# Output norm on ScalarE with its table set named, two eight-bit conversions moved to GpSimd, and new orders in a decoder kernel

## The edit

The output norm is computed without the two-column sum and without the spreading matmuls. ScalarE reads bank 7 twice: once to scale by the gain and add bias times gain, once to add the bias and square. One matmul with a 128x128 matrix of two blocks of ones both sums the squares and writes the sum into all 64 rows. ScalarE takes the logarithm and then the exponential with factor -0.5 in place in the bank, and VectorE multiplies. The table set that holds both functions is named at the start, and again before the last tile's logarithm. GpSimd no longer squares or takes that power. GpSimd does the conversion of `x8` to `xqb` and of `w8` to `wbf`, which VectorE did. VectorE's reciprocal of the query sums is done for two position blocks at once, and the scaling of G for both batches at once. The written orders of all engines and of the DMA queue are new; the tile count, the shapes and all other functions stay.

```diff
+        pair_ones = sb("pair_ones", [P, P])
+        half_log = sb("half_log", [P, 1])
+        bo_g8 = sb("bo_g8", [P, 1])
...
+                ch.link(pool.tensor_scalar(g8[:], g8[:], float(C) ** 0.5, 1.0, ALU.mult, ALU.mult))
+                pool.tensor_tensor(bo_g8[:], bo2[:], g8[:], ALU.mult).then_inc(s.g8_ready, 1)
...
+            def dequant_item(k):                      # GpSimd; was on VectorE
+                pool.tensor_tensor(groups(wbf[0:n]), groups(w8[0:n]), spread(w_scale[0:n, k % 2], GX), ALU.mult
+                                   ).then_inc(s.w_quantized, 1)
...
+            def dequant_x(t):                         # GpSimd; was the second half of quantize_x on VectorE
+                pool.wait_ge(s.x_clipped, t + 1)
+                pool.tensor_tensor(groups(xqb[:, t]), groups(x8), spread(xk[2], GX), ALU.mult).then_inc(s.xq_ready, 1)
...
-            def square_y(t):
-                pool.tensor_tensor(Ysq, Ysb, Ysb, ALU.mult).then_inc(s.y_squared, 1)
-            def rsqrt_y(t):
-                pool.tensor_tensor(yrn.rearrange("p i b -> p (i b)"), yss.rearrange("p i b -> p (i b)"),
-                                   minus_half[:], ALU.pow).then_inc(s.y_rn, 1)
...
-                ch.link(dve.tensor_reduce(qsum[:, i], qfold[:, i % 2], X, ALU.add))
-                dve.reciprocal(qsum[:, i], qsum[:, i]).then_inc(s.q_rec_ready, 1)
+                dve.tensor_reduce(qsum[:, i], qfold[:, i % 2], X, ALU.add).then_inc(s.q_summed, 1)
+            def invert_q(f, h):
+                dve.wait_ge(s.q_summed, 4 * f + 2 * h + 2)
+                dve.reciprocal(qsum[:, 2 * h:2 * h + 2], qsum[:, 2 * h:2 * h + 2]).then_inc(s.q_rec_ready, 1)
...
-            def clamp_ss(t):
-                dve.tensor_scalar(yss.rearrange("p i b -> p (i b)"), bank[7][:, 0:2 * NT], 1e-24, None, ALU.max
-                                  ).then_inc(s.y_ss, 1)
             def norm_y(t):
-                dve.scalar_tensor_tensor(out=Ysb, in0=Ysb, scalar=g8[:, 0:1], in1=bank[7][:],
-                                         op0=ALU.mult, op1=ALU.mult).then_inc(s.y_normed, 1)
+                dve.wait_ge(s.y_rn, t + 1)
+                dve.scalar_tensor_tensor(out=Ysb, in0=bank[7][:], scalar=1e12, in1=Ysb,
+                                         op0=ALU.min, op1=ALU.mult).then_inc(s.y_normed, 1)
...
+            act.preload_act_table_set("natural_log_exp_and_others")
...
-                act.activation(Ysb, bank[7][:], ACT.Identity, bias=bo2[:, 0:1]).then_inc(s.y_biased, 1)
+                act.activation(Ysb, bank[7][:], ACT.Identity, bias=bo_g8[:, 0:1], scale=g8[:, 0:1]).then_inc(s.y_biased, 1)
+            def square_y(t):
+                act.activation(Ysq, bank[7][:], ACT.Square, bias=bo2[:, 0:1]).then_inc(s.y_squared, 1)
+            def log_y(t):
+                act.wait_ge(s.y_summed, t + 1)
+                if t == T - 1:
+                    act.preload_act_table_set("natural_log_exp_and_others")
+                act.activation(bank[7][:], bank[7][:], ACT.Ln, scale=SS_SCALE).then_inc(s.y_log, 1)
+            def exp_y(t):
+                act.activation(bank[7][:], bank[7][:], ACT.Exp, bias=half_log[:], scale=-0.5).then_inc(s.y_rn, 1)
...
-            def sum_squares(t):
-                for i in range(NT):
-                    last = pe.matmul(bank[7][:, 2 * i:2 * i + 2], Ysq[:, P * i:P * i + P], halves[:],
-                                     start=True, stop=True)
-            def spread_rn(t):
-                for i in range(NT):
-                    for par in range(2):
-                        last = pe.matmul(bank[7][C * par:C * par + C, P * i:P * i + P],
-                                         yrn[:, i, par:par + 1].to_broadcast([P, C]), ident[:],
-                                         start=True, stop=True)
+            def wide_squares(t):
+                pe.wait_ge(s.y_biased, t + 1)
+                pe.wait_ge(s.y_squared, t + 1)
+                pe.matmul(bank[7][:], pair_ones[:], Ysq, start=True, stop=True).then_inc(s.y_summed, 1)
```

More of the change, by code:

```diff
@@ L466, in _ @@
             load_ctx(3)
-            transpose_item(3)
+            load_item(6)
             transpose_item(4)
-            load_item(6)
+            transpose_item(5)
+            load_item(7)
             load_ctx(4)
             load_ctx(5)
[L472 to L478, removed]
             load_item(8)
-            load_item(9)
             transpose_item(6)
             transpose_item(7)
-            load_ctx(9)
[L484 to L492, removed]
+            load_ctx(6)
+            transpose_x(0)
+            load_ctx(7)
+            load_item(9)
+            transpose_x(1)
+            transpose_item(8)
+            load_item(10)
+            load_ctx(8)
+            load_item(11)
+            transpose_item(9)
+            load_item(12)
+            transpose_item(10)
+            load_ctx(9)
             load_item(13)
             transpose_item(11)
+            load_ctx(10)
+            load_item(14)
+            load_ctx(11)
+            transpose_item(12)
+            load_item(15)
+            transpose_item(13)
+            transpose_item(14)
+            load_ctx(12)
             load_ctx(13)
[L496 to L499, removed]
+            transpose_item(15)
             load_ctx(14)
             load_ctx(15)
-            transpose_item(14)
-            transpose_item(15)
             transpose_x(2)
             transpose_x(3)
+            transpose_x(4)
             transpose_h(0, 0)
             transpose_h(0, 1)
-            transpose_x(4)
             transpose_x(5)
@@ L702, in _ @@
             shift_item(0)
-            for n in range(0, 5):
-                norm_scores(n)
+            norm_scores(0)
+            dequant_item(0)
+            norm_scores(1)
+            norm_scores(2)
+            norm_scores(3)
+            norm_scores(4)
             shift_aw(1)
             dequant_aw(0)
+            shift_item(1)
             norm_scores(5)
@@ L710, in _ @@
             norm_scores(6)
-            shift_item(1)
+            dequant_item(1)
+            shift_item(2)
             norm_scores(7)
-            shift_item(2)
+            dequant_item(2)
             shift_item(3)
+            shift_item(4)
+            dequant_item(3)
             dequant_aw(2)
-            shift_item(4)
+            shift_item(5)
             shift_aw(3)
@@ L761, in _ @@
             norm_p(2, 0, 0)
+            fold_p(2, 3)
             norm_p(2, 0, 1)
-            x1_rsqrt(4)
-            x2_rsqrt(0)
             norm_p(2, 1, 0)
             norm_p(2, 1, 1)
+            x2_rsqrt(0)
+            fold_p(3, 0)
+            x1_rsqrt(7)
             norm_p(2, 2, 0)
             norm_p(2, 2, 1)
-            fold_p(2, 3)
-            x1_rsqrt(5)
-            square_y(1)
-            fold_p(3, 0)
-            fold_p(3, 1)
-            norm_p(2, 3, 0)
-            norm_p(2, 3, 1)
-            rsqrt_y(1)
+            norm_p(2, 3, 0)
+            dequant_item(5)
+            norm_p(2, 3, 1)
+            x1_rsqrt(8)
+            shift_item(6)
+            add_y(1)
+            fold_p(3, 1)
+            fold_p(3, 2)
+            x1_rsqrt(9)
+            fold_p(3, 3)
+            shift_x(0)
+            x1_rsqrt(10)
             norm_p(3, 0, 0)
-            shift_x(0)
-            fold_p(3, 2)
-            add_y(1)
             norm_p(3, 0, 1)
-            fold_p(3, 3)
             norm_p(3, 1, 0)
             norm_p(3, 1, 1)
-            x1_rsqrt(6)
+            dequant_x(0)
             x2_rsqrt(1)
@@ L824, in _ @@
             x2_rsqrt(3)
+            fold_p(5, 2)
+            fold_p(5, 3)
+            shift_x(2)
+            shift_item(8)
+            fold_p(6, 0)
             norm_p(5, 2, 0)
             norm_p(5, 2, 1)
-            fold_p(5, 3)
-            fold_p(6, 0)
             norm_p(5, 3, 0)
-            shift_x(3)
-            norm_p(5, 3, 1)
-            shift_item(7)
-            square_y(4)
-            x1_rsqrt(11)
-            rsqrt_y(4)
-            fold_p(6, 1)
+            norm_p(5, 3, 1)
+            shift_item(9)
+            dequant_item(8)
+            dequant_x(2)
+            add_y(4)
+            x1_rsqrt(14)
+            fold_p(6, 1)
+            shift_x(3)
             fold_p(6, 2)
-            add_y(4)
-            x1_rsqrt(12)
             x2_rsqrt(4)
             norm_p(6, 0, 0)
-            fold_p(6, 3)
+            dequant_x(3)
             norm_p(6, 0, 1)
@@ L845, in _ @@
             norm_p(6, 1, 1)
+            fold_p(6, 3)
+            dequant_item(9)
+            shift_x(4)
             norm_p(6, 2, 0)
@@ L1388, in _ @@
             q_sum(0, 3)
-            k_max(2, 0, 0)
+            scale_g(0)
+            invert_q(0, 1)
+            k_max(2, 0, 1)
             q_max(1, 1)
             q_shift(1, 1)
-            k_max(2, 0, 1)
-            q_sum(1, 0)
+            k_max(2, 1, 0)
+            k_max(2, 1, 1)
+            x1_stats(4)
             q_max(1, 2)
             q_shift(1, 2)
-            k_max(2, 1, 0)
```

(350 more changed lines are left out.)

1660 lines of the change are left out of this document (783 added, 877 removed), and 62 rows, old and new, of the table transposed.

## The program it belongs to

```python
def attn(x):                       # softmax attention across the batch, at each position
    q = jnp.transpose(x, (2, 0, 1))
    prob = jax.nn.softmax(jnp.einsum('lnc,lmc->lnm', q, q) / C ** 0.5, axis=-1)
    return x + jnp.transpose(jnp.einsum('lnm,lmc->lnc', prob, q), (1, 2, 0))

def xattn(q, kv, Wq, Wk, Wv, Wo, bo, g):      # linear attention, 8 heads of 64
    qh = softmax over the head's channels (q Wq) * SCALE
    kh = softmax over the positions (kv Wk);  vh = kv Wv
    context = jnp.einsum('bhdn,bhen->bhde', kh, vh)
    out = jnp.einsum('bhde,bhdn->bhen', context, qh).reshape(b, HIDDEN, -1)
    out = jnp.einsum('bcn,oc->bon', out, Wo) + bo[None, :, None]
    norm = jnp.maximum(jnp.sqrt(jnp.sum(out * out, axis=1, keepdims=True)), 1e-12)
    return out / norm * g * np.sqrt(DIM)

def mx_linear(x, w):               # both operands rounded to 8 bits, one scale per 32 elements
    return jnp.einsum('bsh,oh->bso', mx_qdq(x), mx_qdq(w))

def ffn(x):
    return mx_linear(jax.nn.silu(mx_linear(x, w_gate)) * mx_linear(x, w_up), w_down)

x = layernorm(x + attn(x))         # x, ctx: (32, 64, 512) float32
x = layernorm(x + xattn(x, ctx, ...))
x = layernorm(x + ffn(x))          # FFN width 1376
```

## Baseline

| | before |
|---|---|
| measured, median of 3 | 690.81 us |
| the profiled execution | 688.46 us, span 686.7 us |
| TensorE (PE) matmul busy | 620.8 us, 90% |
| VectorE (DVE) busy | 592.1 us, 86% |
| GpSimd (POOL) busy | 494.1 us, 72% |
| ScalarE (ACT) busy | 447.3 us, 65% |
| chain that ended last | PE 43%, DVE 25%, POOL 12%, issue 11%, ACT 4% |

### Its profile

The page is one execution under the profiler, slowest core; times in us unless marked ns, Lnnn a source line. Parts: engine busy times, 40 slices in busy tenths (PEclk is TensorE's granted clock), DMA queues, the critical chain, the costliest instruction groups (busy, mean ns, idle before and its releaser), DMA issues.

```text
span 686.7 us, 13891 instructions
## 1 busy us (share of the span) xinstructions
PE 620.8 (90%) x5216; PEld 357.5 (52%) x5216; DVE 592.1 (86%) x897; ACT 447.3 (65%) x821; POOL 494.1 (72%) x632
## 2 busy tenths in 40 slices
PE   0738998899999999999999999999999998999983
PEld 0638987445455554545545545445455654444431
DVE  1757999899998999999999999999888569899992
ACT  3418664889687878868678777777777642345443
POOL 1522676789889879879978877887786747777773
PEclk9957999999999999999999999999999999999997
DMA  8992031000110020110002010000000003434544
GB/s 315 159 214 102 2 101 55 16 24 1 24 32 2 1 54 16 32 32 16 24 9 71 1 39 28 21 24 16 7 2 7 9 9 59 76 93 82 130 119 119
DMA packets 62466, 36.80 MB, mean 54 GB/s; under 512 B 44736, under 2 KB 52928, under 8 KB 62400
## 3 DMA queue, kind: packets, MB, share of 16 engines
q1 hardware_dynamic: 62400, 35.93, 21.9%
HBM read 21.82 MB, written 4.19 MB: 38 GB/s over the span
## 4 chain that ended last, share of the span: by engine, by line
PE 43%; DVE 25%; POOL 12%; issue 11%; ACT 4%; DMA 3%; SPq 1%; DVEq 0%; POOLq 0%; ACTq 0%
PE banks L2895 6%; PE banks L2815 5%; PE banks L2848 5%; PE banks L2858 5%; PE banks L2932 5%; PE banks L2825 4%; PE banks L2872 4%; PE banks L2783 3%; DVE big L1165 3%; POOL big L651 2%; DVE big L1171 2%; DMA big<-in_x_dram 2%; DVE banks L1254 2%; POOL big L643 2%; PE banks L2949 2%
## 5 line engine op out<-in xcount | busy, mean ns | idle before, releaser
L1938 ACT ACTIVATE big<-banks 128x512 f32<-128x512 f32 x288 | 159.6, 597 | 60.7 <-PE banks L2848 24.9
L651 POOL TENSOR_TENSOR big<-big 128x512 f32<-128x512 f32 x128 | 133.5, 1062 | 14.8 <-DVE big L1185 14.6
L1999 ACT ACTIVATE big<-banks,big 128x512 f32<-128x512 f32 x128 | 87.6, 690 | 41.9 <-DVE big L1165 41.2
L1165 DVE TENSOR_REDUCE big<-banks 128x1 f32<-128x512 f32 x128 | 82.7, 676 | 13.0 <-PE banks L2815 12.6
L643 POOL TENSOR_TENSOR big<-big 128x512 f32<-128x512 f32 x64 | 82.1, 1287 | 11.0 <-ACT big L2004 10.8
L1171 DVE TENSOR_REDUCE big<-banks 128x16 f32<-128x1024 f32 x64 | 77.1, 1205 | 5.4 <-PE banks L2825 5.1
L1176 DVE TENSOR_TENSOR big<-banks,big 128x1024 f32<-128x1024 f32 x64 | 78.1, 1220 | 2.0 <-PE banks L2858 0.3
L2848 PE MATMUL banks<-ident,big 128*128 128x128 f32 x512 | 73.9, 279 | 4.6 <-ACT big L1938 2.6
L2848 PEld LDWEIGHTS banks<-ident,big 128*128 128x128 f32 x512 | 56.0, 142 | 41.6 <-issue 22.5
L2858 PEld LDWEIGHTS banks<-ident,big 128*128 128x128 f32 x512 | 56.1, 142 | 39.2 <-issue 20.9
L2858 PE MATMUL banks<-ident,big 128*128 128x128 f32 x512 | 74.3, 280 | 0.6 <-ACT big L1938 0.5
(11 more groups left out here) (107 smaller groups left out, 1180.7 us busy)
## 6 DMA issues: line engine op xcount, KB each, us to landing
big<-in_x_dram SPq DMA_DIRECT2D x8, 1024.0 KB, 13.8
big<-in_ctx_dram SPq DMA_DIRECT2D x16, 256.0 KB, 2.7
out_dram<-big SPq DMA_DIRECT2D x16, 256.0 KB, 2.3
big<-in_L_ffn_w_down_dram SPq DMA_DIRECT2D x4, 688.0 KB, 10.6
big<-in_L_ffn_w_gate_dram SPq DMA_DIRECT2D x10, 256.0 KB, 2.8
big<-in_L_ffn_w_up_dram SPq DMA_DIRECT2D x10, 256.0 KB, 2.9
big<-big SPq DMA_TRANSPOSE x48, 2.6
wg_area<-in_L_xattn_Wq_dram SPq DMA_DIRECT2D x2, 128.0 KB, 10.9
```

The lines of the kernel that those rows point to most:

```text
L651: pool.tensor_tensor(e, e, r, ALU.mult).then_inc(s.p_ready, 1)
L1165: dve.tensor_reduce(kneg[:, par, i:i + 1], bank[par], X, ALU.max, negate=True).then_inc(s.k_max_ready, 1)
L1938: return act.activation(dst, src, ACT.Copy)
L1999: act.activation(EK[:, f % 2, par, i], bank[par], ACT.Exp, bias=kneg[:, par, i:i + 1], accum_out=ksum[:, f % 2, par, i:i + 1]).then_inc(s. ...
```

## Measured

Change in run time: -2.9%.

| | before | after |
|---|---|---|
| measured, median of 4 | 690.74 us | 671.16 us (669.72 to 672.73) |
| ratio | | 0.9713, 95% interval 0.968 to 0.9746 |
| span of the profiled execution | 686.7 us | 668.4 us |
| TensorE busy, and the rest of the span | 620.8, 65.9 us | 607.3, 61.1 us |
| VectorE, ScalarE, GpSimd busy | 592.1, 447.3, 494.1 us | 558.9, 474.1, 479.0 us |

The account below looks back on a forecast made before the run. The prediction took TensorE to bound the cross-attention, with VectorE close behind. From 690.8 us it took 23 us of TensorE work and added 3 us of waits on ScalarE: 671 us, between 664 and 682.

Parts of the forecast that it names:

- TensorE bounds the kernel here.: In the cross-attention TensorE is busy 48.85 us of 50, so work leaving it shortens each tile if VectorE gets shorter too.
- about 30 us: In the cross-attention, the time the forecast gave one tile of the kernel before.
- One wide matmul costs 0.50 us, so 1.55 us a tile leave TensorE.: Output norm on TensorE: 0.98 and 1.07 us leave, about 0.50 us comes; 21.7 us over fourteen tiles, about 23 at most.
- Waits on ScalarE give back 2 to 4 us.: Cross-attention: ScalarE gains three passes, 2 us a tile, becoming the tightest newcomer; waits on it cost two to four us.
- 25.5 of 28.5 us: ScalarE's forecast load in a tile after the change, with its three added passes of about 0.69 us.
- the way to 700 us: ScalarE delays the transposes' copies, GpSimd's conversions the query norm; TensorE waits over 2 us more a tile; slower 0.04.
- VectorE loses more than TensorE, so it doesn't take over.: VectorE loses 16.1 + 12.5 us of conversions and several us by merged reciprocals and clamp, about 2 us a tile.
- GpSimd comes out about even.: GpSimd gains conversions of about 1 us each, some 30 us, and loses the power, 27.0 us, and the squaring.
- No table load recurs per tile, two near the end are off the path.: ScalarE: with logarithm and exponential in one named set no loads recur per tile; two near the end cost nothing.

## Review

### Why the prediction was right, and which of its steps were not

The forecast was 671 us, between 664 and 682; 671.16 us was measured. The direction held, and so did the mechanism in the changed kernel: there TensorE's work sets the time. In the kernel before, less work on TensorE was not enough. That the number was met to 0.2 us is luck: two steps missed in opposite directions and nearly cancelled, one by 7.4 us over 14 tiles (the price of the wide matmul), the other by more than 8 us (3 us of waits given back were forecast, and 5.7 us were gained).

**The main cause.** The norm's new form takes work off TensorE, which sets the pace of the cross-attention, and the rewritten orders keep TensorE fed, so that the saving arrives. Over the same 12 tiles of the cross-attention (tile 2 to tile 13) the kernel before took 317.8 us (TensorE busy 309.4, idle 8.4) and the changed one 301.0 us (298.3, 2.7): 11.1 us less work and 5.7 us less idle, 16.8 of the 18.3 us of span. Neither part did it by itself. In this table the new orders hold the merged reciprocals and G scaling as well, and each kernel that mixes old and new has steps in orders that were not made for them:

| orders | norm | conversions on | measured |
|---|---|---|---|
| old | old | VectorE | 690.7 us |
| old | new | VectorE | 698.7 us |
| old | old | GpSimd | 694.8 us |
| old | new | GpSimd | 696.3 us, and 699.1 with ScalarE's steps placed otherwise |
| new | old | VectorE | 709.5 us |
| new | old | GpSimd | 704.3 us |
| new | new | VectorE | 683.9 us |
| new | new | GpSimd | 671.2 us |

**"TensorE bounds the kernel here."** Right for the changed kernel: with the wide matmul issued twice per tile it took 681.7 us, and over 12 tiles the added 8.9 us of TensorE work made 8.3 us of time. For the kernel before it was only half true. There the new norm took 8.3 us of work off TensorE over 12 tiles and the tiles took as long as before, 318.1 us, with TensorE's idle time up from 8.4 to 17.0 us. Being busy 97% of the time was no proof that less work would mean less time: the freed time came back as waits behind ScalarE's copies out of PSUM, 11.7 us beside 3.0. Nor is TensorE alone in the changed kernel: 16.1 us more of VectorE's work made 10.2 us of time over the 12 tiles. The tile of "about 30 us" was too long as well; over these 12 tiles it took 317.8/12 = 26.5 us, and 25.1 after the change.

**"One wide matmul costs 0.50 us, so 1.55 us a tile leave TensorE."** This step failed. The row that it divided has 256 issues, two for each of 128 calls, and each call writes only 64 rows; two calls for the two halves go side by side. So 64.4/128 = 0.50 us is half the price of such a pair, and the pair takes 64.4/64 = 1.01 us. The timeline of the changed kernel shows a pair of those (first line) and the wide one (second line):

```profile
295.39 1.08 PE L2936 MATMUL banks<-big 128*64 128x512 f32 x4
...
297.32 1.02 PE L2966 MATMUL banks<-big,pair_ones 128*128 128x512 f32 x2
```

Four issues of the half-wide form take as long as two of the full form: the halves run beside each other. So the wide matmul costs 1.03 us, the two small groups cost 0.98 + 1.07 = 2.05 us, and 2.05 - 1.03 = 1.02 us a tile can leave TensorE, and the sum over 14 tiles should have been 14.3 us, not 21.7. Measured over 12 tiles it was 0.93 us a tile. The page "TensorE: Matmul & The Clock Gate" of the Trainium skill says, in its part on packing small matmuls, that several matmuls placed in different tiles of the array run at the same time, and lists placements by columns among them. This trace agrees, 1.08 us for four issues beside 1.02 us for two.

**"Waits on ScalarE give back 2 to 4 us."** This failed too, the other way. ScalarE did go to 263.5 of 301.0 us, 88%, near the forecast's 25.5 of 28.5 us in share (a tile has 22.0 of 25.1 us), but TensorE's idle time fell by 5.7 us. In the changed kernel's orders TensorE waited only 0.8 us behind ScalarE over the 12 tiles. The danger was real: with the new norm alone in the old orders TensorE waited 11.7 us behind ScalarE's copies, beside 3.0 us in the kernel before. But that is 0.7 us more a tile and not the over 2 us that the forecast named as the way to 700 us, and it only ate the saving: the 12 tiles took 318.1 us. This kernel's 698.7 us came from behind them, where it needed 10.3 us more than the kernel before, with two table loads around the logarithm of tile 14. The forecast gave the new orders no term of their own. By the runs they matter as much as its largest term (they hold the merged reciprocals and G scaling as well): with nearly the same work on each engine the kernel took 696.3 us in the old orders and 671.2 us in the new ones.

**"VectorE loses more than TensorE, so it doesn't take over."** Right, and needed; VectorE lost 25.5 us over the 12 tiles, TensorE 11.1. With the conversions back on VectorE the kernel took 683.9 us, 12.8 us more, and TensorE's idle time over 12 tiles went from 2.7 to 10.8 us while VectorE was busy 93% of them. In the old orders, with the old norm, the same relief brought nothing (694.8 us): TensorE waited 3.9 us for GpSimd's square, which came later, beside 0.9 us before.

**"GpSimd comes out about even."** Not quite, and to the good side: 494.1 us became 479.0, as the squares' 17.2 us and the power's 27.0 us left and 16.9 + 14.9 + 2.1 us of conversions came.

**"No table load recurs per tile, two near the end are off the path."** Right. The changed kernel has four loads in all, two of them around the last tile's logarithm. TensorE had work meanwhile, mostly of the feed-forward: it was busy for 11.55 of the 11.6 us from 562.8 to 574.4 us. ScalarE there:

```profile
562.99 1.28 ACT L2059 ACT_TABLE_LOAD   x1 [0.34 <-PE banks L2966]
564.28 0.58 ACT L2060 ACTIVATE banks<-banks 128x512 f32<-128x512 f32 x1
564.90 0.66 ACT L2064 ACTIVATE banks<-banks,half_log 128x512 f32<-128x512 f32 x1
565.58 1.28 ACT L2073 ACT_TABLE_LOAD   x1
566.87 0.98 ACT L2073 ACTIVATE big<-banks 128x448 f32<-128x448 f32 x2
```

The page "ScalarE: Activation LUTs" of the Trainium skill, section on table sets, lists the natural-log-exp set as one that holds both functions, so that logarithm and exponential share a load. The trace agrees: none stands between the two. The same page of the Trainium skill, in its section on what a load costs, states some 2.66 us for a switch, 1283 ns of load and the rest a drain. Here the load is 1.28 us and the next SiLU starts 1.29 us after the load began, so the measured price at this place is 1.3 us.

**What stays open.** Which engine's order matters most wasn't separated, since the order of the transposes binds TensorE and ScalarE together. The mixed kernels carry steps placed by hand, so 33.1 us for the old norm in the new orders and 8.0 us for the new norm in the old ones hold the harm of those places too; how good each mix would be in orders made for it isn't known. With the new norm alone in the old orders nearly all of the loss against the kernel before lies behind tile 14's first query logits (217.0 beside 206.7 us), where the logarithm met the SiLU's table; what the table loads cost there wasn't measured by itself. With both moves in the old orders that last stretch is 11.3 us longer than in the changed kernel, and the 12 tiles 15.9 us. The merged reciprocals and G scaling weren't run alone, so the gain that is put to the new orders holds them. They take 6.8 us of work off VectorE over the 12 tiles (273.7 beside 280.6 us); at the rate that the conversions showed, 10.2 us of time for 16.1 us of work, that is an estimate of some 4 us of the 15.9.

### What to carry to other kernels

When several engines are over 85% busy in fixed orders, price a move together with the orders: nearly the same work on each engine took 696.3 us in orders cut to the old durations and 671.2 us in orders cut to the new ones. Look at the stretch behind the repeated part too: a function that needs another table can meet it there. Split a stretch of equal work into the busy and the idle time of the engine that leads, in both kernels; a saving that comes back as idle time (8.3 us less busy, 8.6 us more idle) is a matter of order and coupling, not of the saving. Price a matmul from a row with the same number of output rows: in this kernel two 64-row matmuls that run side by side took the time of one 128-row matmul.

### What was not expected of the hardware

A single full-width float32 matmul of 512 columns takes as long as eight small spreading matmuls: 1.03 us beside 17.1/16 = 1.07 us. The gain on TensorE is nearly the two-column sums alone, 0.98 us a tile, whose eight issues cost that much for two columns of output each: each loads 128x128 weights, and the loads took as long as the matmuls (15.6 and 15.7 us in all):

```profile
L2902 PEld LDWEIGHTS banks<-halves,big 128*128 128x128 f32 x128 | 15.6, 191 | 2.3 <-POOL big L664 1.3 <-issue 0.8
```

That the loads are what those matmuls wait for wasn't tested.

GpSimd does the conversion from eight bits of 128x512 in 1.06 us, beside 0.89 us (weights) and 1.01 us (inputs) on VectorE, so that this work could move at 5 to 19% more time each.
